# q and k kept as float32 rows, split per head on GpSimd, and the first heads placed among the last projections

### Which function is being tuned?

```python
Q = (x @ Wq + bq).reshape(B, S, H, Hd)          # K, V likewise
scores = jnp.einsum('bqhd,bkhd->bhqk', Q, K) * scale
scores = scores + _alibi_bias(S, H, x.dtype)[None]   # slope[h] * (k - q)
attn = jax.nn.softmax(scores, axis=-1)
out = jnp.einsum('bhqk,bkhd->bqhd', attn, V).reshape(B, S, D)
x = _layernorm(x + out @ Wo + bo)
x = _layernorm(x + ffn(x))       # low-rank, gelu
```

### Which lines change?

q and k leave PSUM once, as float32, and are stored as rows. Ahead of each head, they are loaded in a layout of 128 partitions x 512 elements, split on GpSimd into two bfloat16 parts (pass 1) and two float32r parts (pass 2), stored, and loaded into the operands. Pass 2 is one float32r matmul of 54 rows for each 128 keys x 512 queries, alternating between partitions 0 and 64. The maxima have two float32r parts and are turned in a slot of the banks of pass 2. Values are multiplied in two halves of 256 columns. ScalarE copies half of the transposed x. Projections and attention are one block; pass 1 of head 0 and eight chunks of head 1 stand between the last batch's projections, which use four banks instead of eight.

```diff
-        parts = {n: sb("parts_" + n, [P, KC, PARTS, S], BF16) for n in names}
+        full = [sb(f"full{i}", [P, S]) for i in range(len(HALVES))]
...
+        def add_bias(act, b):
+            for i, (n, c, j) in enumerate(tiles):
...
+                nc.scalar.activation(full[i // NB][:, j * N:(j + 1) * N], banks[(b * SLOTS + XG + i) % RING], ACT.Identity,
+                                     bias=bias[:, c:c + 1], scale=scale).then_inc(full_ready, 1)
...
-                    nc.vector.tensor_tensor(rest[:, i % 2, :], full[:, i % 2, :], dst[:, c, 0, cols],
-                                            ALU.subtract).then_inc(rest_ready, 1)
-                    nc.vector.tensor_copy(dst[:, c, 1, cols], rest[:, i % 2, :]).then_inc(part2_out, 1)
-                    nc.vector.tensor_tensor(dst[:, c, 2, cols], rest[:, i % 2, :], dst[:, c, 1, cols],
-                                            ALU.subtract).then_inc(split_done, 1)
...
+                    nc.tensor.matmul(turned_max(head), neg_parts[head % 2][:, :], ident[:, :],
+                                     start=True, stop=True).then_inc(max_turned, 1)
...
-                    for g in range(0, P, Q):
-                        last = nc.tensor.matmul(bank(par, b)[g:g + Q, :], k2[par][0:R2, t * P + g:t * P + g + Q],
-                                                q2[par][0:R2, j * N:(j + 1) * N], start=True, stop=True)
...
-                        nc.tensor.matmul(bank(par, b + i)[:, :], ka[par][a:a + RA, keys], qa[par][a:a + RA, :],
-                                         start=True, stop=False)
...
-                        nc.tensor.matmul(bank(par, b + i)[:, :], kb[par][a:a + RB, keys], qb[par][a:a + RB, :],
-                                         start=False, stop=True).then_inc(block_made, 1)
+                def block_of(head, t, j):
+                    b, a, par = t * NB + j, j % 2 * 64, head % 2
...
+                    nc.tensor.matmul(scores2[slot % XB], exact(k2[par][a:a + R2, t * P:(t + 1) * P]),
+                                     exact(q2[par][a:a + R2, j // 2 * N:(j // 2 + 1) * N]),
+                                     start=True, stop=True).then_inc(block_made, 1)
...
+                for b in range(B):
+                    first_phase["transpose_x"](pe, b)
+                    for i in range(QK):
+                        first_phase["project_tile"](pe, b, i)
+                        if b == B - 1:
+                            pass1_chunk(0, 2 * i)
+                            pass1_chunk(0, 2 * i + 1)
+                    for i in range(VG):
+                        first_phase["project_values"](pe, b, i)
+                        if b == B - 1 and i < FIRST // 2:
+                            pass1_chunk(1, 2 * i)
+                            pass1_chunk(1, 2 * i + 1)
+                        if b == B - 1 and i == FIRST // 2:
+                            pe.wait_ge(ident_in, 16)
+                            turn_max(0)
...
+                for b in range(2, B):
+                    first_phase["store_rows"](sp, b)
+                    first_phase["store_values"](sp, b)
+                load_max(0)
...
+                def split_rows(head):
+                    whole, clear = row_sb[head % 2][:, :, :], zeros[:, :].rearrange("p (n x) -> p n x", n=2)
...
+                    nc.gpsimd.tensor_tensor(coarse_sb[:, :, 0, :], whole, clear, ALU.add).then_inc(high_made, 1)
+                    nc.gpsimd.tensor_tensor(exact(fine_sb[:, :, 0, :]), whole, clear, ALU.add).then_inc(high_made, 1)
+                    pool.wait_ge(high_made, 2 * head + 1)
+                    nc.gpsimd.tensor_tensor(coarse_sb[:, :, 1, :], whole, coarse_sb[:, :, 0, :], ALU.subtract).then_inc(parts_made, 1)
+                    pool.wait_ge(high_made, 2 * head + 2)
+                    nc.gpsimd.tensor_tensor(exact(fine_sb[:, :, 1, :]), whole, fine_sb[:, :, 0, :], ALU.subtract).then_inc(parts_made, 1)
```

More of the change, by code:

```diff
@@ L8 @@
 F32 = mybir.dt.float32
+F32R = mybir.dt.float32r
 BF16 = mybir.dt.bfloat16
@@ L27, with exact, bfloat16_parts @@
 SCALE = float(HD) ** -0.5
-PARTS = 3
-SPLIT_ROWS = PARTS * HD + PARTS
 VW = 2 * HD
-def split_constant(x):
+CUT = S * HD // P
+def exact(ap):
+    return ap.bitcast(F32R)
+def bfloat16_parts(x):
     parts, rest = [], x.astype(np.float32)
-    for _ in range(PARTS):
+    for _ in range(3):
         part = rest.astype(mybir.dt.np(BF16))
@@ L46, in alibi_rows, with projections @@
     ramp = slopes[:, None] * np.arange(S, dtype=np.float32)[None, :]
-    return split_constant(ramp), split_constant(-ramp)
+    return {"alibi_k_coarse": bfloat16_parts(ramp), "alibi_q_coarse": bfloat16_parts(-ramp),
+            "alibi_k_fine": float32r_parts(ramp), "alibi_q_fine": float32r_parts(-ramp)}
 HALVES = [(n, c) for n in range(2) for c in range(KC)]
[L54 to L63, removed]
+XG = KC * NB
+QK = 2 * KC * NB
+VG = NT // 2
+SLOTS = XG + QK + VG
+RING = 4
+def projections(nc, outer, pairs, x, weights, biases, rows, v_rows, identity_in, x_room):
     names = ("q", "k")
-    parts_stored, v_stored, alibi_stored = stores_done
     with ExitStack() as ctx:
@@ L108, in project_and_split @@
-        XG = KC * NB
-        QK = 2 * KC * NB
-        VG = NT // 2
-        tiles = [(n, c, j) for n, c in HALVES for j in range(NB)]
[L113 to L121, removed]
@@ L124, in last_value_tile @@
[L124 to L144, removed]
@@ L146, in add_last_bias @@
[L146 to L167, removed]
+        transposed = sem("transposed")
+        xT_ready = [sem(f"xT_ready{c}") for c in range(KC)]
+        projected = sem("projected")
@@ L196, in _ @@
[L196 to L211, removed]
-                    pe.wait_ge(x_in[j], b * 16 + 16)
[L213 to L220, removed]
-                pe.wait_ge(constants_in, 16 * 6)
[L222 to L239, removed]
-                    last = value_tile(banks[t // 2 % 8], t)
-                    if t % 2:
-                        last.then_inc(v_projected, 1)
-            transpose_and_project(B - 1)
-            pe.wait_ge(part1_out, B * QK)
-            for t in range(NT // 2):
-                last_value_tile(pe, t)
@@ L249, in _, with load_next_x, store_rows @@
-        @block.scalar
-        def _(act):
-            for half_stored in parts_stored:
-                act.sem_inc(half_stored, 16)
+        def load_next_x(sp, b):
+            sp.wait_ge(transposed, b * XG)
+            load_x(sp, b)
+        def store_rows(sp, b):
+            for i, (n, c) in enumerate(HALVES):
+                sp.wait_ge(full_ready, b * QK + (i + 1) * NB)
+                sp.dma_start(rows[b * H + c * HH:b * H + (c + 1) * HH, n, :, :], full[i][:, :]).then_inc(rows_stored[i], 16)
@@ new lines, in store_values, with rows_of, values_of @@
+        def store_values(sp, b):
+            sp.wait_ge(v_ready, (b + 1) * VG)
+            sp.wait_ge(ones_set, 1)
+            sp.dma_start(v_rows[b * H:(b + 1) * H, :, :].rearrange("h p n -> p h n"),
+                         v_sb[:, :, :, :].rearrange("p h t w -> p h (t w)")).then_inc(v_stored, 16)
+        def rows_of(sp, head):
+            for i, (n, c) in enumerate(HALVES):
+                if c == head % H // HH:
+                    sp.wait_ge(rows_stored[i], 16 * (head // H + 1))
+        def values_of(sp, head):
+            sp.wait_ge(v_stored, 16 * (head // H + 1))
@@ new lines, in transpose_x @@
+        def transpose_x(pe, b):
+            if b == 0:
+                pe.wait_ge(ident_in, 16)
+            for g in range(XG):
+                j, c = divmod(g, KC)
+                if c == 0:
+                    pe.wait_ge(x_in[j], b * 16 + 16)
+                bank = free_bank(pe, b * SLOTS + g)
+                for i in range(NB):
+                    last = nc.tensor.transpose(bank[:, i * P:(i + 1) * P], x_sb[:, j * 4 + i, c * P:(c + 1) * P], ident[:, :])
+                last.then_inc(transposed, 1)
@@ new lines, in project_tile @@
+        def project_tile(pe, b, i):
+            n, c, j = tiles[i]
+            if b == i == 0:
+                pe.wait_ge(constants_in, 16 * 6)
+            if n == c == 0:
+                for ready in xT_ready:
+                    pe.wait_ge(ready, b * NB + j + 1)
+            bank = free_bank(pe, b * SLOTS + XG + i)
+            for h in range(KC):
+                last = nc.tensor.matmul(bank, w_sb[names[n]][:, h, c * P:(c + 1) * P],
+                                        xT[:, h, j * N:(j + 1) * N], start=(h == 0), stop=(h == KC - 1))
+            last.then_inc(projected, 1)
@@ new lines, in project_values, with free_banks @@
+        def project_values(pe, b, i):
+            bank = free_bank(pe, b * SLOTS + XG + QK + i)
+            for t in (2 * i, 2 * i + 1):
+                for h in range(KC):
+                    last = nc.tensor.matmul(bank[:, t % 2 * D:(t % 2 + 1) * D], xT[:, h, t * P:(t + 1) * P],
+                                            w_sb["v"][:, h, :], start=(h == 0), stop=(h == KC - 1))
```

(215 more changed lines are left out.)

459 lines of the change are left out of this document (163 added, 296 removed).

### Where does the old version spend its time?

How to read it: one execution, slowest core, us unless ns; L and a number is a source line. 1 busy time by engine, 2 the same in 40 slices (tenths; PEclk the granted TensorE clock), 3 DMA queues, 4 the chain that set the end, 5 groups by cost and what they waited for, 6 DMA issues and landing times. The chain is left out here.

```text
span 3028.0 us, 67792 instructions
## 1 busy us (share of the span) xinstructions
PE 2907.8 (96%) x26944; PEld 1032.1 (34%) x26944; DVE 2759.8 (91%) x2836; ACT 2460.2 (81%) x4552; POOL 222.4 (7%) x392
## 2 busy tenths in 40 slices
PE   9947999999999999999999999999999999998897
PEld 5622333333333333333333333333333333324665
DVE  7838999999999999999999999999999999984776
ACT  4422999999999999999999999999999999996443
POOL 3000000000000000000000000000000000003443
PEclk9976999999999999999999999999999999999999
DMA  7644222222222222222222222222222222224441
GB/s 243 249 167 148 69 77 80 80 79 80 78 79 77 77 81 81 81 81 80 81 79 79 80 80 75 78 78 79 79 79 78 80 79 79 78 75 140 130 125 57
DMA packets 144181, 285.69 MB, mean 94 GB/s; under 512 B 26096, under 2 KB 65904, under 8 KB 143760
## 3 DMA queue, kind: packets, MB, share of 16 engines
q1 hardware_dynamic: 143888, 281.60, 30.1%
HBM read 213.10 MB, written 69.21 MB: 93 GB/s over the span
## 5 line engine op out<-in xcount | busy, mean ns | idle before, releaser
L674 DVE TENSOR_REDUCE b_chunk_max<-pair 128x1 f32<-128x1024 f32 x2048 | 2412.8, 1220 | 116.8 <-PE pair L511 94.5
L641 ACT ACTIVATE b_probs<-pair 128x512 f32<-128x512 f32 x4096 | 2216.5, 598 | 225.3 <-PE pair L541 31.9
L564 PE MATMUL pair<-b_probs,b_v 128*32 128x512 f32 x8192 | 1058.7, 592 | 0.2 <-ACT b_probs L641 0.2
L511 PE MATMUL pair<-b_k,b_q 54*128 54x512 bf16 x4096 | 792.7, 384 | 63.3 <-DVEq L678 45.7
L541 PE MATMUL pair<-b_q,b_k 105*32 105x512 bf16 x8192 | 809.4, 385 | 6.7 <-issue 0.8
L511 PEld LDWEIGHTS pair<-b_k,b_q 54*128 54x128 bf16 x4096 | 196.9, 93 | 821.6 <-issue 635.0
L541 PEld LDWEIGHTS pair<-b_q,b_k 105*32 105x32 bf16 x8192 | 213.5, 93 | 755.2 <-ACT b_probs L641 710.9
L551 PE MATMUL pair<-b_qa,b_ka 51*128 51x512 bf16 x2048 | 390.7, 378 | 4.1 <-ACT b_probs L641 3.8
L554 PE MATMUL pair<-b_qb,b_kb 54*128 54x512 bf16 x2048 | 389.4, 377 | 0.0
L564 PEld LDWEIGHTS pair<-b_probs,b_v 128*32 128x32 f32 x8192 | 253.8, 110 | 87.9 <-ACT b_probs L641 1.3
L695 POOL TENSOR_TENSOR b_neg_parts<-b_neg_max,b_zeros 128x16 bf16<-128x16 f32 x64 | 14.2, 222 | 2390.8 <-DVE b_neg_max L666 2390.8
(11 more groups left out here) (70 smaller groups left out, 1104.2 us busy)
## 6 DMA issues: line engine op xcount, KB each, us to landing
b_ka<-k_parts SPq DMA_DIRECT2D x128, 204.0 KB
b_k<-k_parts SPq DMA_DIRECT2D x192, 128.0 KB
v_rows<-a_v SPq DMA_DIRECT2D x4, 4096.0 KB, 19.6
b_q<-q_parts SPq DMA_DIRECT2D x128, 128.0 KB
b_kb<-k_parts SPq DMA_DIRECT2D x128, 128.0 KB
b_v<-v_rows SPq DMA_DIRECT2D x64, 256.0 KB
out_raw<-b_out SPq DMA_DIRECT2D x64, 256.0 KB, 2.0
b_k<-k_parts SPq DMA_DIRECT2D x64, 204.0 KB
```

Source lines behind the costliest of these rows:

```text
L511: last = nc.tensor.matmul(scores1[c % 2][:, i * N:(i + 1) * N], q1[par][a:a + R1, t * P:(t + 1) * P], k1[par][a:a + R1, keys + i * N:keys ...
L564: last = nc.tensor.matmul(out_ps[32 * j:32 * j + VW, :], v2[par][:, t, :], probs[:, t % PR, j * N:(j + 1) * N], start=(t == 0), stop=(t == ...
L641: nc.scalar.activation(probs[:, t % PR, j * N:(j + 1) * N], scores2[(b + par) % XB][:, :], ACT.Exp).then_inc(exp_done, 1)
L674: nc.vector.tensor_reduce(chunk_max[par][:, c:c + 1], scores1[c % 2][:, :], AX.X, ALU.max).then_inc(chunk_read, 1)
```

### How fast was the old version?

| what | value |
|---|---|
| time, median of 3 runs | 3030.14 us (3029.56 to 3039.19) |
| profiled execution: time, span | 3029.8 us, 3028.0 us |
| TensorE busy | 2907.8 us (96%) |
| VectorE busy | 2759.8 us (91%), of it chunk maxima 2412.8 us |
| ScalarE busy | 2460.2 us (81%), of it exponents 2216.5 us |
| GpSimd busy | 222.4 us (7%) |
| DMA moved | 285.69 MB |
| one store of v (4096 KB), issue to landing | 19.6 us |
| granted TensorE clock, 200 to 240 us | 0.52 |
| granted TensorE clock, 1000 to 2000 us | 1.00 |

### Faster or slower?

New time over old: 0.9915, so faster.

The changed kernel takes 3007.1 us (median of 4 runs, 3002.18 to 3009.84) against 3030.49 us before: a ratio of 0.9915, 95% interval [0.9892, 0.9937]. That is faster by 23 us, under 1%, where 74 us were forecast. The profiled execution has a span of 3008.0 us.

What follows compares the result with a forecast made beforehand. The prediction took VectorE to set the pace of attention, with TensorE just under it; 3030 less 49 us at the start and 25 us in the heads gave 2956 us, range 2925 to 3005.

Steps and rivals of the forecast that it cites:

- the one for the start: Start of the kernel: 41 chunks done before pass 2 can start, at 1.19 us each, save 49 us.
- the one for the heads: Attention: if both VectorE stalls go, 62 heads give up to 34 us, of which 25 us were counted.
- The step that failed first: Attention: VectorE sets the pace, with 32 chunk reductions a head, back to back at 1.19 us.
- its two stalls: VectorE in each head: stalls of 0.39 us, where maxima are turned in a pass 1 bank, and 0.16 us.
- 2.35 us for TensorE: TensorE per key block: 0.88 us float32r matmuls, 0.44 chunks and 1.03 values, just under VectorE's 2.38 us.
- the 0.88 us that I allowed: Pass 2 on TensorE: four float32r matmuls of a key block cost at most 0.88 us, at the bfloat16 pitch.
- the strongest way to a slower kernel: Pass 2: four float32r matmuls cost 1.74 us, a block 3.21 us, about 3,830 us in all; slower overall had 0.19.
- The other step that failed: Start: pass 2 can start near 230 us still, with about 41 chunks done by then, saving 49 us.
- GpSimd's splitting staying off the path: GpSimd in each head: two pairs of operations on 512 elements a row stay far inside 38 us.

### Why was the prediction wrong?

**The main cause of the measured gain** is the one forecast: chunks of pass 1 done among the last projections. With those 40 chunks alone put back behind the projections, and all else kept, the kernel took 3029.5 us against 3007.1 us with the change and 3030.5 us before. Of the 30.2 us by which the change is ahead at the 42nd chunk, that placement is 15.6 us; the other 14.6 us stay with the chunks put back, where attention loses 13.8 us again. The forecast was faster by 74 us and the result is faster by 23 us: the direction and the mechanism at the start were right. Of the two terms of the sum, the one for the start was wrong in size (49 forecast, 30 got) and the one for the heads in kind (25 forecast, nothing got).

**The step that failed first** is that VectorE sets the pace of attention, so that 62 heads give up 25 of 34 us when its two stalls go. The chunk reductions stand in the rows without a gap, 1.22 us each at a spacing of 1.18 or 1.19 us, and I took that for VectorE's own pace. In the changed kernel it isn't: with VectorE's reduction cut to half the columns it took 3006.6 us, no change, and two chunks still took 2.35 us, now with 0.43 and 0.55 us of idle time. Chunks with nothing else to wait for go at 1.13 us, which the trace of the kernel before already showed while the chunks of its first heads ran alone, from 246 to 275 us ((28.38 - 1.23) / 24):

```profile
246.20 28.38 DVE L674 TENSOR_REDUCE b_chunk_max<-pair 128x1 f32<-128x1024 f32 x25 [0.16 <-PE pair L511]
```

There TensorE waited about 0.5 us for VectorE ahead of nearly every chunk; in the middle of the same trace (1000 to 2000 us) its weight loads waited for a chunk's maximum 26 times, 5.8 us in all, and for ScalarE's exponents 776 times, 287 us. So the kernel before was not at VectorE's pace either, as far as its trace shows; no run cut its maxima short. Two records at 1.13 us overlap by 0.09 us, so a wait of that size doesn't show as idle time. The two stalls did not go with the turned maxima in another bank: 0.39 and 0.16 us became 0.30 and 0.44 us. Over all heads the median went from 38.65 to 38.64 us (the head of 38.71 us that the forecast read was a slower one), so the term was worth under 1 us, not 25.

The Trainium skill, page "Perfetto Trace Analysis", section "Identifying the Most-Contended Engine", says that for VectorE occupancy is a fair measure of how close a kernel is to its roofline, and that the engine with the highest occupancy is to be optimized first. This case's trace disagrees: VectorE was busy 977 of 1000 us in the middle, ScalarE 903, and half of VectorE's work could go for nothing. The measurement decides. Of matmul busy time the same section says that it is no good measure of that; with the values in one go TensorE was 922 of 1000 us busy though it had less work and a block was 0.4 us longer, which agrees.

**What sets the pace of the changed kernel instead** is TensorE's own queue, and a wait for ScalarE on top of it. With VectorE's and ScalarE's work both halved, a key block fell from 2.36 to 2.24 us, with every half block at 1.12 us, while both other engines waited in each half: 2.24 us is TensorE's. The other 0.12 us is a wait for ScalarE, since halving VectorE's work alone left the block as it was; by the program it is for one of the three PSUM banks that ScalarE reads. I had forecast 2.35 us for TensorE; that the total was close is luck, since its parts were wrong both ways. A chunk and two float32r matmuls take 0.46 us when another chunk follows, so four float32r matmuls are about 0.48 us (an estimate, 2 x (0.46 - 0.22)), less than the 0.88 us that I allowed: two of them at partitions 0 and 64 take about as long as a bfloat16 pair did. The values went the other way: 0.86 us in one go before, 2 x 0.57 us in halves. Where values follow, a chunk and its two matmuls take 0.55 us, so a block adds up to 2 x (0.57 + 0.55) = 2.24 us. At the two places tried the halves can't be joined: with the values multiplied in one go the kernel took 3327 or 3420 us by their place, and ScalarE ran dry for 0.66 or 0.72 us a block. So the change made pass 2 shorter and the values longer, and a block stayed within 0.02 us of what it was. Float32r at the float32 record pitch of 0.435 us, the strongest way to a slower kernel, did not happen.

**The other step that failed** is that pass 2 can start near 230 us still, so that 41 chunks of 1.19 us, 49 us, are saved. The 41 chunks were done, but pass 2 started at 254 us, and at the 42nd chunk the kernel was 30.2 us ahead, not 49. The forecast saw that the loads of the first maxima stand behind the last store of v, and that wait came (14.1 us). It missed the same queue earlier on: the store of batch 1's v stood behind the splits of the first heads, so VectorE couldn't write batch 2's values, and TensorE stood still for 23.7 us. With only the order of SyncE's queue changed (these two, and the load of batch 3's x moved up) the kernel took 2985.0 us, 22 us less; both pauses went, and a new one of 15.3 us came, where ScalarE waited for rows whose store still stood behind the splits.

**GpSimd's splitting staying off the path** held for the heads: its four operations take 1.16 to 1.28 us each, about 5 us of a head's 38 us. At the start it did not quite: ahead of the first store of split parts SyncE's queue waited 12.5 us for the first split, of which GpSimd's own work was 5 us, and the late store of v stood behind that too.

Together: 49 forecast and 30 got at the start; 25 forecast for the heads, where the pace stayed and 8 us were lost, most of them in one head with a stall of 5.5 us; 2 us lost at the end. The trace points to maxima that were loaded late, behind a store of split parts in SyncE's queue; no run moved that load, so what made the stall is not shown. Nor was the kernel before measured with shorter exponents, so TensorE's own share of its 2.38 us stays open.

### What carries over to other kernels?

An engine whose records touch each other isn't thereby the limit: compare their spacing with that of the same instruction where it runs alone, take the difference for waiting, and test it with a run that cuts the engine's work short. When an engine produces into a few banks for another, cost the longest stretch in which it produces nothing against what the banks hold; shortening its total work doesn't help if that stretch grows. Work moved among earlier work inherits the order of the one queue that feeds both: go through that queue store by store before counting the overlap as gain.

### What did the runs show of the hardware?

- Going from values (32-column tiles) to the next chunk costs TensorE 0.14 us, an estimate from rows: 0.86 us of values ahead of another 32-column matmul (kernel before) become 1.00 us ahead of a chunk, and each half 0.57 us, while two halves in a row also take 1.00 us.
- Two float32r matmuls of 54 rows x 512 columns at partitions 0 and 64 take about 0.24 us of the queue (0.46 us with a chunk, less 0.22 us), next to the 0.22 us of a bfloat16 pair: float32r ran at about the bfloat16 pitch.
- TensorE paused from about 142 to 165 us. Its granted clock was 0.64 from 140 to 160 us and 0.88 in the 40 us after (means of a stretch, between its levels of 1.2 and 2.4 GHz); in the variant that did not pause there it stayed at 1.00, the upper level, from 140 to 160 us.
